# Deep layers in a new order, with the clamp and the divide of the probabilities on GpSimd

**Profile.** How to read it: one execution, slowest core, us unless ns; L and a number is a source line. 1 busy time by engine, 2 the same in 40 slices (tenths; PEclk the granted TensorE clock), 3 DMA queues, 4 the chain that set the end, 5 groups by cost and what they waited for, 6 DMA issues and landing times.

```text
span 5834.4 us, 147107 instructions
## 1 busy us (share of the span) xinstructions
PE 4697.9 (81%) x66028; PEld 2682.4 (46%) x66028; DVE 3743.9 (64%) x4537; ACT 2325.0 (40%) x2527; POOL 3022.5 (52%) x1329
## 2 busy tenths in 40 slices
PE   6997699765688888888888886578888888888887
PEld 3443333332355555555555553245555555555554
DVE  5465366324477777777777764477777777777774
ACT  1341244341244444444444442244444444444443
POOL 0010000000577777777777760287777777777772
PEclk7797799766799999899989987589999999999998
DMA  2000000000010111111111111011111111111110
GB/s 63 1 1 0 0 1 1 0 0 0 30 28 23 48 26 28 39 29 45 24 43 26 26 25 46 0 29 26 25 45 26 45 25 44 26 45 25 26 25 22
DMA packets 78095, 144.44 MB, mean 25 GB/s; under 512 B 18728, under 2 KB 24944, under 8 KB 75824
## 3 DMA queue, kind: packets, MB, share of 16 engines
q1 hardware_dynamic: 77488, 135.23, 9.0%
HBM read 39.75 MB, written 1.05 MB: 7 GB/s over the span
## 4 chain that ended last, share of the span: by engine, by line
PE 52%; issue 21%; DVE 14%; ACT 7%; POOL 6%; DMA 0%; SPq 0%; DVEq 0%; POOLq 0%
PE psum L1031 13%; PE psum L1093 6%; PE psum L1081 5%; PE psum L1062 5%; PE psum L1000 5%; DVE arena L1296 4%; PE psum L1014 3%; ACT arena L1186 3%; PE psum L1048 3%; DVE arena L1309 3%; DVE arena L1305 3%; POOL arena L1409 2%; PE psum L524 2%; POOL arena L1411 2%; PE psum L1130 2%
## 5 line engine op out<-in xcount | busy, mean ns | idle before, releaser
L1409 POOL TENSOR_TENSOR arena<-arena,minus_half 128x16 f32<-128x16 f32 x384 | 1124.5, 2928 | 975.8 <-DVE arena L1298 972.8
L1414 POOL TENSOR_TENSOR arena<-arena 128x1024 f32<-128x1024 f32 x384 | 889.1, 2315 | 30.1
L1411 POOL TENSOR_TENSOR arena<-arena 128x1024 f32<-128x1024 f32 x384 | 903.5, 2353 | 0.0
L1186 ACT ACTIVATE arena<-psum 128x1024 f32<-128x1024 f32 x384 | 393.3, 1024 | 1044.1 <-PE psum L1031 1043.9
L1296 DVE TENSOR_REDUCE arena<-arena 128x16 f32<-128x1024 f32 x384 | 467.0, 1216 | 470.6 <-ACT arena L1186 468.7
L1031 PE MATMUL psum<-deep_wqkv,arena 128*128 128x512 f32 x768 | 455.2, 723 | 249.2 <-DVE arena L1309 240.0
L1031 PE MATMUL psum<-arena 128*128 128x512 f32 x768 | 422.0, 676 | 185.6 <-DVE arena L1309 183.5
L1048 PEld LDWEIGHTS psum<-w_ident,arena 128*128 128x128 f32 x3072 | 399.3, 152 | 253.6 <-issue 249.3
L1424 POOL MEMSET arena<- 128x33 f32 x4 | 0.4, 127 | 992.4 <-DVE std L1643 992.4
L1288 DVE TENSOR_TENSOR arena<-arena 128x1024 f32<-128x1024 f32 x192 | 491.7, 2561 | 6.6
L1305 DVE TENSOR_TENSOR arena<-psum,arena 128x1024 f32<-128x1024 f32 x384 | 467.5, 1218 | 0.0
(11 more groups left out here) (256 smaller groups left out, 7782.2 us busy)
## 6 DMA issues: line engine op xcount, KB each, us to landing
arena<-arena SPq DMA_DIRECT2D x672, 128.0 KB, 2.4
deep_wqkv<-in_deep_wqkv SPq DMA_DIRECT2D x6, 1536.0 KB, 7.2
arena<-in_deep_wqkv SPq DMA_DIRECT2D x6, 1536.0 KB, 6.9
arena<-arena SPq DMA_DIRECT2D x96, 64.0 KB, 2.0
deep_wo<-in_deep_wo SPq DMA_DIRECT2D x6, 512.0 KB, 7.5
arena<-in_deep_wo SPq DMA_DIRECT2D x6, 512.0 KB, 7.5
deep_w<-in_deep_w SPq DMA_DIRECT2D x6, 341.0 KB, 7.6
arena<-in_deep_w SPq DMA_DIRECT2D x6, 341.0 KB, 7.6
```

The costliest lines, as they stand in the source:

```text
L1186: nc.scalar.activation(qk_sq[:, HALVES[half], :], qk_half, ACT.Square).then_inc(de.deep_qk_squared, 1)
L1409: nc.gpsimd.tensor_tensor(h_inv[a % 2][:, hs], h_sum[a % 2][:, hs], minus_half[:, :], ALU.pow).then_inc(de.deep_inv_ready, 1)
L1411: nc.gpsimd.tensor_tensor(dst[:, hs, :], dst[:, hs, :], turned[:, hs, :], ALU.add).then_inc(de.deep_summed, 1)
L1414: nc.gpsimd.tensor_tensor(dst[:, hs, :], dst[:, hs, :], over(h_inv[a % 2][:, hs], [P, LHEADS, LD]), ALU.mult).then_inc(de.deep_roped, 1)
```

**Old kernel.**

- median of 3 runs: 5850.63 us (5849.75 to 5853.7)
- profiled execution, its own time: 5836.1 us
- its span in the profile: 5834.4 us
- busy, whole span: TensorE, DVE, ScalarE, GpSimd: 4697.9, 3743.9, 2325.0, 3022.5 us
- DVE head sum (L1296), 384 times: mean 1.216 us
- DVE clamp (L1298), mean in 2600 to 3600 us: 0.190 us
- GpSimd power of 128x16 (L1409), 384 times: mean 2.928 us
- GpSimd power of 128x4 (L1419), mean in 2600 to 3600 us: 1.016 us
- GpSimd scaling product (L1414), 384 times: mean 2.315 us

**Task.**

```python
def attn_layer(x, Wqkv, qs, ksc, Wo):            # x is shifted by one position in half its channels
    q, k, v = jnp.split(x @ Wqkv, 3, -1)         # 16 heads of 64
    q = l2norm(q) * qs                           # t / max(norm(t), 1e-12)
    k = l2norm(k) * ksc
    q = q * cos * scale + rotate_half(q) * sin * scale
    k = k * cos * inv + rotate_half(k) * sin * inv
    out = local_attention(q, k, v)               # windows of 32, each looks at itself and the one before
    return out @ Wo                              # softmax(sim - mask) @ v inside

def ffn_layer(x, g, bln, W1, b1, W2, b2):
    xn = (x - mu) / jnp.sqrt(var + 1e-05) * g + bln
    a, gate = jnp.split(xn @ W1 + b1, 2, -1)
    return a * jax.nn.gelu(gate, approximate=False) @ W2 + b2
```

**Change tried.** Scores and softmax move from four to two steps behind the projection, and the mix from five to three. DVE's row of operations on a half is split: the two rotary products stand ahead of the head sum. The clamp of the head sums and the product of the exponentials with the inverse row sums are GpSimd's. The output projection is cut in two pieces of 3 and 5 matmuls, the down projection and the mean have bank 7, and the feed-forward parts stand in other steps. The diff, cut to its core; of the four lists (deep_pe, deep_act, deep_dve, deep_pool) only the new side is shown:

```diff
...
-        def probs_turn_pe(pe, c, j, s):
+        def probs_turn_pe(pe, c, j):
             i = c * ALL + j
             pe.wait_ge(de.deep_probs_ready, i + 1)
-            if s < ALL + 3:
-                pe.wait_ge(de.deep_v_kept, c * ALL + s - 2)
+            if j + 1 < ALL:
+                pe.wait_ge(de.deep_turn_kept, 2 * (i + 2))
...
-        def turn_pe(pe, c, a, half, s):
+        def turn_pe(pe, c, a, half):
             i = c * ALL + a
             pe.wait_ge(de.deep_roped, 2 * i + half + 1)
-            if half == 1:
+            if half == 1 and a >= 1:
+                pe.wait_ge(de.deep_v_kept, i)
+            elif half == 1:
                 pe.wait_ge(de.deep_turn_kept, 2 * i + 1)
-            elif s >= 5:
-                pe.wait_ge(de.deep_probs_kept, c * ALL + s - 4)
-            elif s >= 3:
-                pe.wait_ge(de.deep_v_kept, c * ALL + s - 2)
...
-        def value_pe(pe, c, a, s):
-            unit_, t = a // TILES, a % TILES
-            if s - 1 < ALL:
-                pe.wait_ge(de.deep_turn_kept, 2 * (c * ALL + s))
+        def value_pe(pe, c, a):
+            i, unit_, t = c * ALL + a, a // TILES, a % TILES
+            if a + 1 < ALL:
+                pe.wait_ge(de.deep_turn_kept, 2 * i + 3)
             else:
-                pe.wait_ge(de.deep_probs_kept, c * ALL + s - 4)
+                pe.wait_ge(de.deep_probs_kept, i)
...
-        def wo_pe(pe, c, m):
+        WO_FIRST = 3
+        def wo_first_pe(pe, c, m):
             g_ = c * UNITS + m
             pe.wait_ge(de.deep_o_kept, TILES * (g_ + 1))
             if m >= 1:
+                pe.wait_ge(de.deep_hidden_ready, 3 * (g_ - 1) + 2)
+            wo = layer_of(m).wo
+            for pair in range(WO_FIRST):
+                nc.tensor.matmul(bank(6), wo[:, pair, :], oT[:, pair, :], start=(pair == 0), stop=False)
+        def wo_rest_pe(pe, c, m):
+            wo = layer_of(m).wo
+            for pair in range(WO_FIRST, PAIRS):
+                last = nc.tensor.matmul(bank(6), wo[:, pair, :], oT[:, pair, :], start=False, stop=(pair == PAIRS - 1))
+            last.then_inc(de.deep_attn_ready, 1)
...
         def down_pe(pe, c, m):
             pe.wait_ge(de.deep_hidden_ready, 3 * (c * UNITS + m) + 3)
             for j, (c0, rows) in enumerate(DIB):
-                last = nc.tensor.matmul(bank(6), layer_of(m).w2[0:rows, j, :], hidden[0:rows, j, :], start=(j == 0), stop=(j == 2))
+                last = nc.tensor.matmul(bank(7), layer_of(m).w2[0:rows, j, :], hidden[0:rows, j, :], start=(j == 0), stop=(j == 2))
             last.then_inc(de.deep_ffn_ready, 1)
...
         def deep_pe(pe, c):
             for s in range(LAST + 1):
                 n, t = s // TILES, s % TILES
+                ending, begun = 0 <= n - 2 < UNITS, 0 <= n - 1 < UNITS
                 if s < ALL:
                     qk_pe(pe, c, s, 0)
+                if t == 0 and ending:
+                    mean_pe(pe, c, n - 2)
+                if t == 1 and ending:
+                    gate_pe(pe, c, n - 2, 0)
                 if 0 <= s - 1 < ALL:
+                    turn_pe(pe, c, s - 1, 0)
+                if 0 <= s - 2 < ALL:
+                    scores_pe(pe, c, s - 2)
+                if t == 2 and ending:
+                    a_pe(pe, c, n - 2, 2)
+                if 0 <= s - 2 < ALL:
+                    value_pe(pe, c, s - 2)
+                if t == 0 and ending:
+                    var_pe(pe, c, n - 2)
+                if s < ALL:
+                    qk_pe(pe, c, s, 1)
+                if t == 3 and begun:
+                    wo_rest_pe(pe, c, n - 1)
+                if t == 1 and ending:
+                    gate_pe(pe, c, n - 2, 1)
+                if 0 <= s - 1 < ALL:
+                    turn_pe(pe, c, s - 1, 1)
+                if 0 <= s - 3 < ALL:
+                    mix_pe(pe, c, s - 3)
+                if t == 1 and ending:
                     gate_pe(pe, c, n - 2, 2)
                     a_pe(pe, c, n - 2, 0)
+                if t == 2 and ending:
+                    down_pe(pe, c, n - 2)
+                if t == 0 and ending:
+                    spread_pe(pe, c, n - 2)
+                if t == 2 and begun:
+                    wo_first_pe(pe, c, n - 1)
+                if 0 <= s - 2 < ALL:
+                    probs_turn_pe(pe, c, s - 2)
+                if t == 1 and ending:
                     a_pe(pe, c, n - 2, 1)
...
         def deep_act(act, c):
             for s in range(LAST + 1):
                 n, t = s // TILES, s % TILES
+                ending = 0 <= n - 2 < UNITS
+                if t == 1 and ending:
                     affine_act(act, c, n - 2)
+                if 0 <= s - 3 < ALL:
+                    probs_act(act, c, s - 3)
+                if s < ALL:
+                    square_act(act, c, s, 0)
+                if 0 <= s - 1 < ALL:
+                    turn_act(act, c, s - 1, 0)
+                if t == 0 and ending:
                     ln_square_act(act, c, n - 2)
+                if 0 <= s - 2 < ALL:
+                    value_act(act, c, s - 2)
+                    exp_act(act, c, s - 2)
+                if s < ALL:
+                    square_act(act, c, s, 1)
+                if t == 1 and ending:
                     gelu_act(act, c, n - 2, 0)
                     gelu_act(act, c, n - 2, 1)
                 if 0 <= s - 1 < ALL:
                     turn_act(act, c, s - 1, 1)
+                if t == 1 and ending:
+                    gelu_act(act, c, n - 2, 2)
+                if 0 <= s - 3 < ALL:
+                    o_act(act, c, s - 3)
...
+        def max_dve(dve, c, j):
             i = c * ALL + j
             dve.wait_ge(de.deep_scores_ready, i + 1)
             nc.vector.tensor_reduce(row_max, scores, AX.X, ALU.max).then_inc(de.deep_max, 1)
+        def less_max_dve(dve, c, j):
+            i = c * ALL + j
             dve.wait_ge(de.deep_max, i + 1)
             if j >= 2:
                 dve.wait_ge(de.deep_probs_turned, i - 1)
             nc.vector.tensor_tensor(probs[j % 2], scores, row_max.rearrange("p (a r o) -> p a r o", r=2, o=1).broadcast_to(
                 [P, PAIRS, 2, 2 * WIN]), ALU.subtract).then_inc(de.deep_less_max, 1)
-        def divide_dve(dve, c, j):
+        def row_sum_dve(dve, c, j):
             i = c * ALL + j
             dve.wait_ge(de.deep_exped, i + 1)
+            if j >= 1:
+                dve.wait_ge(de.deep_probs_ready, i)
             nc.vector.tensor_reduce(row_sum, flat[j % 2], AX.X, ALU.add).then_inc(de.deep_row_sum, 1)
             dve.wait_ge(de.deep_row_sum, i + 1)
             nc.vector.reciprocal(row_inv, row_sum).then_inc(de.deep_row_inv, 1)
-            dve.wait_ge(de.deep_row_inv, i + 1)
-            nc.vector.tensor_tensor(flat[j % 2], flat[j % 2], over(row_inv, R), ALU.mult).then_inc(de.deep_probs_ready, 1)
-        def rope_dve(dve, c, a, half):
+        def parts_dve(dve, c, a, half):
             i, t = c * ALL + a, a % TILES
             hs, shape = HALVES[half], [P, LHEADS, LD]
             dve.wait_ge(de.deep_qk_squared, 2 * i + half + 1)
-            if a >= 2:
-                dve.wait_ge(de.deep_inv_ready, 2 * i - 3 + half)
-            nc.vector.tensor_reduce(h_sum[a % 2][:, hs], qk_sq[:, hs, :], AX.X, ALU.add).then_inc(de.deep_sq_summed, 1)
-            dve.wait_ge(de.deep_sq_summed, 2 * i + half + 1)
-            nc.vector.tensor_scalar(h_sum[a % 2][:, hs], h_sum[a % 2][:, hs], NORM_FLOOR, None, ALU.max).then_inc(de.deep_clamped, 1)
             if half == 0 and a // TILES % NB == 0:
                 dve.wait_ge(de.deep_tabs_ready, TILES * (c * DEPTH + a // TILES // NB) + t + 1)
             if a >= 1:
...
+        def squares_dve(dve, c, a, half):
+            i, hs = c * ALL + a, HALVES[half]
+            if a >= 2:
+                dve.wait_ge(de.deep_inv_ready, 2 * i - 3 + half)
...
             shift_dve(dve, c, 1)
             for s in range(LAST + 1):
                 n, t = s // TILES, s % TILES
+                ending, begun = 0 <= n - 2 < UNITS, 0 <= n - 1 < UNITS
+                if t == 3 and ending:
+                    end_dve(dve, c, n - 2)
                 if s < ALL:
+                    parts_dve(dve, c, s, 0)
+                if 0 <= s - 2 < ALL:
+                    max_dve(dve, c, s - 2)
+                if t == 2 and ending:
+                    hidden_dve(dve, c, n - 2, 1)
+                if 0 <= s - 2 < ALL:
+                    less_max_dve(dve, c, s - 2)
                 if s < ALL:
+                    squares_dve(dve, c, s, 0)
+                if t == 2 and ending:
+                    hidden_dve(dve, c, n - 2, 2)
+                if 0 <= s - 2 < ALL:
+                    row_sum_dve(dve, c, s - 2)
+                if t == 0 and ending:
                     var_dve(dve, c, n - 2)
+                if s < ALL:
+                    parts_dve(dve, c, s, 1)
                 if t == 2 and 2 <= n + 1 < UNITS:
                     shift_dve(dve, c, n + 1)
+                if t == 0 and ending:
```

(138 more changed lines are left out.)

**After the run.** Run time went down by 9.5%.

The changed kernel takes 5293.77 us, the median of 4 runs (5286.82 to 5300.14); the kernel before took 5850.19 us beside it. The ratio is 0.9049 (95% interval 0.9033 to 0.9065): 556 us or 9.5% faster. The forecast was 5390, in the range 5260 to 5570.

The account below looks back on a forecast made before the run. GpSimd at 17.6 us a turn, with TensorE at 16.4 nearly full, was taken to bound the deep layers; 18.6 a turn instead of 21.0 gains 2.4 on 192 turns, 460 us, so 5390 us, range 5260 to 5570.

Parts of the forecast that it names:

- TensorE waits for DVE's second rotary product; most of that wait goes.: Deep layers: TensorE's largest wait, 82.7 us in the 1000 us from 2600, is for this product and should mostly go.
- It goes because DVE loses the divide and the clamps (3.1 us a turn), and the loop the head sum and clamp.: DVE loses 2.68 + 2 x 0.19 = 3.1 us a turn; the projection, square and products loop shortens by 2 x 1.4.
- The divide costs DVE 2.68 us.: On DVE the divide stands between the two halves and takes 2.68 us a turn, which the move frees.
- GpSimd becomes the fullest engine, floor 17.6 us a turn.: GpSimd: present work 14.3 us, divide 1.9, two clamps 0.3 each, inverse deviation 0.25, gaps some 0.5; 17.6 a turn.
- 18.6 us a turn, 2.4 less.: Deep layers: two nearly full, coupled engines miss the floor; 18.6 us a turn, 2.4 gained on 192 turns, 460 us.

**Why the prediction was right, and where its reason was wrong.**

The change made the kernel 9.5% faster, 5850.2 to 5293.8 us. A turn below is one step of the pipeline, one tile. **The main cause is the new order of the lists, not the work moved to GpSimd.** With the new order and all work on its old engines the kernel took 5166.0 us, ratio 0.8852; with the moves alone, in the old order, 5850.7 us, ratio 1.0024. Within the new order the moves are a loss of 2.0% of the time before, some 115 us, and the divide makes it: with the divide alone back on DVE the kernel took 5158.8 us, ratio 0.8836.

Point by point:

- *TensorE waits for DVE's second rotary product; most of that wait goes.* Right as an outcome: 91.8 us in 1000 before, none in the same 1000 after.
- *It goes because DVE loses the divide and the clamps (3.1 us a turn), and the loop the head sum and clamp.* This is the step that failed. Taking the divide and clamps off DVE in the old order left 83.2 of the 91.8 us, and DVE stood longer for ScalarE's square instead (161.3 us in 1000, 101.2 before). All 36 waits were at the projection of a tile's second half, which waits for the products of the first half; these stand ahead of the divide in DVE's list. Putting the products ahead of the head sum in the old order cut that wait to 43.2 us, but gave it back as a longer wait for the inverse deviation on GpSimd, 58.4 to 107.9 us, and the kernel took 5859.5 us. In the new places of scores, mix and feed-forward parts, with the head sum still ahead of the products, it took 5467.7 us, ratio 0.9377. So the new places are worth 6.2% by themselves, and products first (with GpSimd's first power behind its sum) another 5.3% only on top of them. The prediction had no term for the places. With the new places alone the wait for the product fell from 91.8 to 24.7 us: scores and values now stand between a tile's two projections. In one step read, TensorE took 5.8 us from the turning to the second projection, 1.07 of them idle, and didn't wait for DVE; in the old list it turned for 0.9 us and then waited 3.96. And in the old list GpSimd's power for the layer norm stands behind both halves of its step's rotary work, and TensorE waits for it; in the new one it follows the first rotary sum, and that wait fell from 58.4 to 16.0 us with the new places alone and to 5.4 in the changed kernel.
- *The divide costs DVE 2.68 us.* That was its duration in a collision. It takes 1.22 us where it begins during GpSimd's power. In the new order with all work on its old engines it mostly does: its mean is 1.28 us, and GpSimd's product has a mean of 1.94. With the divide alone back on DVE, about half of the divides begin in GpSimd's sum, and the mean is 1.44. The old place, always during GpSimd's rotary sum, made it 2.68 and the product behind it 2.76. The move to GpSimd traded 1.3 to 1.4 us on an engine with slack for 1.90 us on one without.
- *GpSimd becomes the fullest engine, floor 17.6 us a turn.* Right: it is 93.5% busy, 935.05/54.6 = 17.1 us a turn without gaps. The clamp was put at 0.3 and took 0.25; the product at 1.90 took 1.93. But this is what the change pays, not what it gains: TensorE waits 60.2 us in 1000 for the divide, and behind the long waits it works slower (from 2538 to 2543 us at a granted clock of 0.50). With 0.64 us a turn taken off GpSimd, by leaving the clamps out, the time fell by 71 of 123 us.
- *18.6 us a turn, 2.4 less.* Over the second deep layer it was 18.12, some 0.5 below; the turn before was 20.65 there and not the 20.98 of the stretch read, so 2.53 less. The 63 us that the shallower pipeline saves at the ends of the two layers were left out: 483 + 63 = 546 us, beside the 549 between the two profiled spans.

The time lay in the range by luck, since two errors met: a cost of the moves of 115 us that was booked as a gain, and a gain of the new order of 670 us (11.5%), of which only the shorter way from projection to products was seen.

Which of the new places makes the 6.2% (scores two behind, mix three behind, the layer norm ahead on GpSimd, the output projection in two pieces) wasn't tried one by one, so how it divides stays open. The waits point to two: in 1000 us the new places alone took 67 us from the wait for the product (scores and values between the two projections) and 42 from the wait for the layer norm's power, and brought a new one of 36.9 for DVE's copy, of which the layer norm's mean is taken. How much of the gain is these waits and how much the granted clock, 0.93 before and 0.98 then, isn't shown either.

**What to carry to other kernels.**

Before work is moved off an engine, ask whether the duration in the profile is its own or that of a collision: an instruction that took 2.68 us took 1.22 at another place of the lists. Before an operation is moved to shorten a wait, see whether it stands ahead of what is waited for: the divide stood behind it. In a pipeline of in-order engines the place in the lists can be worth more than the balance of the loads, and a change that mixes both should be measured apart: here one half gave 11.5% and the other took back 2. Where shortening one wait gains nothing, look for the wait that has grown by the same amount.

**What the runs showed of the hardware.**

Here it depended on the kind of instruction whether DVE and GpSimd held each other up. In the kernel before, from 2000 to 3000 us, all 48 divides began during GpSimd's two-input sum and took 2.41 to 2.70 us. With the new order alone, from 2000 to 3040 us, 44 divides that began during GpSimd's power (2.91 us, 128x16) took 1.22 to 1.23 us and three that began during the sum took 1.93 to 2.56. A DVE copy of 64x511 took 0.42 us beside the power and 2.02 us after the change beside GpSimd's product (timeline after):

```profile
2061.38 2.08 POOL L1447 TENSOR_TENSOR arena<-arena 128x1024 f32<-128x1024 f32 x1
2061.74 2.01 DVE L1379 COPY arena<-z 64x511 f32<-64x511 f32 x1
```

It goes the other way too. With the divide alone back on DVE, a clamp of GpSimd that takes 0.25 us alone began in a divide and took 1.22:

```profile
2518.04 1.47 DVE L1307 TENSOR_TENSOR arena<-arena 128x1024 f32<-128x1024 f32 x1
2518.40 1.22 POOL L1441 TENSOR_SCALAR arena<-arena 128x16 f32<-128x16 f32 x1
```

The Trainium skill, page "SBUF — State Buffer", section "Who interferes with whom", says that a DVE instruction with two SBUF inputs contends with a GpSimd instruction that reads SBUF. The trace agrees for the sum (2.68 us beside it against 1.22). It also says, in "SBUF: two separate sides", that whichever starts first has the pair for the whole instruction; for the power of 16 columns, which takes 2.91 us, the measurement differs: the divide ran beside it in 1.22 us.
